# Slot rounds: two products of 256 columns into an unused bank, between the candidate's product and the reset gate's

## The edit

In each of the 48 units TensorE gets two more products between the candidate's product and the wait for its copy. Each multiplies 256 columns of the hidden weights by the identity, as a float32 product, and writes the first half of bank 3, which nothing reads in these rounds. No semaphore is added or moved.

```diff
-    query_bank, score_bank = banks[1][:, HS:], banks[4]
+    query_bank, score_bank, spare_bank = banks[1][:, HS:], banks[4], banks[3][:, 0:HS]
...
                 pe.matmul(hn_bank, hh_w[:, 2, :], sl, start=True, stop=True).then_inc(hn_ready, 1)
+                for _ in range(2):
+                    pe.matmul(spare_bank, ident[:, :], hh_w[:, 0:2, :].rearrange("p g c -> p (g c)"), start=True, stop=True)
                 pe.wait_ge(hn_kept, u + 1)
                 pe.matmul(r_bank, hh_w[:, 0, :], sl, start=True, stop=False)
```

## The computation

```python
def gru_cell(x, h, wih, whh, bih, bhh):
    gx = x @ wih.T + bih
    gh = h @ whh.T + bhh
    xr, xz, xn = jnp.split(gx, 3, axis=-1)
    hr, hz, hn = jnp.split(gh, 3, axis=-1)
    r = jax.nn.sigmoid(xr + hr)
    z = jax.nn.sigmoid(xz + hz)
    n = jnp.tanh(xn + r * hn)
    return (1.0 - z) * n + z * h
Pn = rmsnorm(P, input_norm_w)
k_proj = Pn @ Wk.T
v_proj = Pn @ Wv.T
for _ in range(NUM_ITERS):
    sn = rmsnorm(slots, slot_norm_w)
    q_proj = sn @ Wq.T
    scores = jnp.einsum('bkd,bmd->bkm', q_proj, k_proj) * SCALE
    attn = jax.nn.softmax(scores, axis=-2)
    attn = attn / (jnp.sum(attn, axis=-1, keepdims=True) + EPS)
    updates = jnp.einsum('bkm,bmd->bkd', attn, v_proj)
    slots = gru_cell(updates, slots, gru_wih, gru_whh, gru_bih, gru_bhh)
return slots
```

## The kernel as it stood

| | |
|---|---|
| median of 3 runs | 2722.15 us (2721.63 to 2723.72) |
| the profiled execution's own time | 2726.19 us |
| its span in the profile | 2723.2 us |
| granted TensorE clock, mean over the span | 0.942 |
| PE (TensorE matmul) busy | 2452.9 us, 90% |
| DVE (VectorE) busy | 1627.0 us, 60% |
| ACT (ScalarE) busy | 1117.5 us, 41% |
| POOL (GpSimd) busy | 729.5 us, 27% |

### Its profile

The page is one execution under the profiler, slowest core; times in us unless marked ns, Lnnn a source line. Parts: engine busy times, 40 slices in busy tenths (PEclk is TensorE's granted clock), DMA queues, the critical chain, the costliest instruction groups (busy, mean ns, idle before and its releaser), DMA issues. The chain is left out here.

```text
span 2723.2 us, 80429 instructions
## 1 busy us (share of the span) xinstructions
PE 2452.9 (90%) x32396; PEld 1900.6 (70%) x32396; DVE 1627.0 (60%) x4015; ACT 1117.5 (41%) x2893; POOL 729.5 (27%) x1567
## 2 busy tenths in 40 slices
PE   6999999989999999999999999785688888768988
PEld 4888888873446899999999999432455556543644
DVE  2777777756885444444444444174577777775954
ACT  2878787861001223223222222311444444434556
POOL 0777777740000000000000000000654444403620
PEclk7999999999999999999999999797888888887989
DMA  2111111116000000000000000103333333300000
GB/s 77 36 33 31 32 31 32 32 44 189 1 1 7 7 14 9 9 9 14 9 9 15 9 9 7 41 1 89 113 94 95 94 94 103 85 1 8 3 9 31
DMA packets 74025, 104.02 MB, mean 38 GB/s; under 512 B 5384, under 2 KB 62992, under 8 KB 72720
## 3 DMA queue, kind: packets, MB, share of 16 engines
q1 hardware_dynamic: 73744, 99.80, 12.4%
HBM read 91.00 MB, written 8.65 MB: 37 GB/s over the span
## 5 line engine op out<-in xcount | busy, mean ns | idle before, releaser
L982 ACT COPY a_v_sb<-banks 128x512 f32<-128x512 f32 x256 | 169.1, 661 | 546.5 <-PE banks L909 546.5
L998 DVE SCALAR_TENSOR_TENSOR a_q_sb<-banks,a_ks_sb 128x512 f32<-128x512 f32 x256 | 177.1, 692 | 266.9 <-PE banks L909 266.9
L909 PE MATMUL banks<-a_xnc_sb,xT_sb 128*64 128x128 f32 x4096 | 269.8, 274 | 7.3 <-DMA a_xnc_sb<-a_xn 6.7
L909 PE MATMUL banks<-a_xnc_sb,a_wv_sb 128*64 128x128 f32 x4096 | 268.6, 273 | 0.0
L1088 POOL COPY e_share_sb<-e_weight_sb 128x32 f32<-128x32 f32 (+1 forms) x8 | 1.6, 212 | 989.1 <-SPq L1043 921.9
L952 PE MATMUL banks<-a_out_sb,a_wo_sb 64*128 64x128 f32 x4096 | 261.2, 278 | 0.9 <-DVE a_xc_sb L1019 0.9
L952 PEld LDWEIGHTS banks<-a_out_sb,a_wo_sb 64*128 64x128 f32 x4096 | 238.1, 188 | 9.2 <-DVE a_out_sb L1008 1.0
L909 PEld LDWEIGHTS banks<-a_xnc_sb,xT_sb 128*64 128x64 f32 x4096 | 233.4, 138 | 9.9 <-issue 8.2
L909 PEld LDWEIGHTS banks<-a_xnc_sb,a_wv_sb 128*64 128x64 f32 x4096 | 233.9, 137 | 0.0
L786 PE MATMUL banks<-a_xn_sb,a_wk_sb 128*64 128x512 f32 x1024 | 221.7, 596 | 2.4 <-PEq L97 2.4
L803 DVE SCALAR_TENSOR_TENSOR a_acc_sb<-banks,a_acc_sb 128x512 f32<-128x512 f32 x248 | 171.6, 692 | 41.5 <-PE banks L786 41.5
(11 more groups left out here) (292 smaller groups left out, 5023.6 us busy)
## 6 DMA issues: line engine op xcount, KB each, us to landing
s_keysT_sb<-ctxT SPq DMA_DIRECT2D x32, 516.0 KB
s_row_rstd_sb<-s_key_rows SPq DMA_DIRECT2D x32, 516.0 KB, 10.2
x_raw_sb<-ctx SPq DMA_DIRECT2D x128, 128.0 KB, 2.1
s_raw_sb<-ctx SPq DMA_DIRECT2D x32, 510.0 KB
a_wo_sb<-a_wo SPq DMA_DIRECT2D x2, 2048.0 KB, 32.8
xT_sb<-xT SPq DMA_DIRECT2D x1, 2048.0 KB, 7.8
a_wk_sb<-a_wk SPq DMA_DIRECT2D x1, 2048.0 KB, 10.0
a_x<-xT_sb SPq DMA_DIRECT2D x1, 2048.0 KB, 14.6
```

Source lines behind the costliest of these rows:

```text
L909: last = pe.matmul(bank[r * LD:(r + 1) * LD, i * LN:(i + 1) * LN], w[:, h * LD:(h + 1) * LD], xnc[k][:, r, :], start=True, stop=True)
L982: act.copy(v[:, :, g * HB:(g + 1) * HB], v_bank[g % 2][:, :].rearrange("p (h n) -> p n h", n=LN)).then_inc(v_kept, 1)
L998: dve.scalar_tensor_tensor(q[:, :, g * HB:(g + 1) * HB], q_bank[g % 2][:, :].rearrange("p (h n) -> p n h", n=LN), 0.0, sums, ALU.max, ALU. ...
```

## Timing with the edit

Change in run time: -0.87%.

| | before | after |
|---|---|---|
| median | 2721.89 us (4 runs) | 2697.49 us (4 runs, 2697.08 to 2700.99) |
| span of the profiled execution | 2723.2 us | 2695.8 us |
| mean granted clock of the span | 0.942 | 0.954 |
| from the first unit's L1692 to the last unit's | 505.4 us | 482.4 us |

The ratio, taken from the means of the runs, is 0.9913, with a 95% interval of 0.9896 to 0.9930. By the medians the kernel is faster by 24.4 us. In the two profiled executions 23.0 us of the 27.4 us between the spans lie in the slot rounds; the rest lies in stages whose code is the same.

A forecast was written before the change was run, and what follows sets the result against it. TensorE was taken as busiest in the slot rounds, where unit follows unit. Cost 0; gain 64 us less 12 us, three quarters of the remaining 52 us, 39 us: 2683 us, range 2662 to 2722 us 8 times in 10.

The forecast's parts named there:

- That the products cost nothing: Slot rounds, wait for the candidate's copy: two added products take 0.86 us, fit into 1.2 us, path cost about zero.
- The way to a slower kernel: Rival, chance of slower 0.12: products at low clock take 1.73 us, overrun the wait about 0.8 us in half the units, 2741 us.
- That filling this wait is what helps: Slot rounds: TensorE idles 1.2 us per wait for ScalarE's copy of the candidate's product; filling it may keep the clock up.
- the ceiling of the sum: Slot rounds: 47 units at full clock, 9.40 us each against 10.77 us on average, would give 64 us.
- 12 us for the slots waits: Taken off the 64 us: nine units wait for the slots, where the clock can still fall.
- The share of three quarters: Part counted of the remaining 52 us, as short waits before the mixes stay; gives 39 us.
- What was left, and where: Nine units' waits for the slots, up to 1.5 us, are not shortened by products and can still let the clock fall.

## Looking back

### Why the prediction was right, and its size too large

The prediction said faster, 2683 us. The kernel went from 2721.89 to 2697.49 us.

**The main cause.** The two products keep TensorE's clock at 2.4 GHz in stretches where it used to drop to 1.2 GHz. In the slot rounds the mean granted clock went from 0.88 to 0.94, that is from 117 us to 53 us at 1.2 GHz, and the rounds from 505.4 to 482.4 us. With the products cut to 16 columns each, everything else the same, the kernel took 2723.31 us against 2724.38 us for the kernel before on that chip, at clock 0.88. With one product it took 2710.24 us at 0.91. The section "What's actually happening" of the page TensorE: Matmul & The Clock Gate of the Trainium skill says that the throttled state is the default and that activity releases it. These three kernels agree: more columns streamed, less time at 1.2 GHz.

**That the products cost nothing: right.** The prediction put 0.86 us of work into a wait of 1.2 us. After the change the wait is 0.35 us in a common unit, the reset gate's product starts 1.80 us after the candidate's as before, and a unit at full clock takes 9.33 us with and without the products. The way to a slower kernel, products at 1.2 GHz that overrun the wait, did not come about: 3 of their 192 passes ran at the low clock, and the median pass took 379 ns, the same as the candidate's own. The prediction also overpriced it. By its own terms the overrun is 1.73 less 1.2, about 0.5 us and not 0.8 us, which in half of the units makes 13 us and a kernel of 2735 us, not 2741 us.

**That filling this wait is what helps: wrong as a reason, though it led to the right sign.** The prediction pointed to the wait for the candidate's copy as what lets the clock fall. With the same two products put behind this wait, so that its 1.21 us stay idle, the clock of the rounds was 0.98 and the kernel took 2706.66 us, still 18 us faster than before. With the products of 16 columns the wait shrank from 57.8 to 41.4 us in all, and the clock stayed at 0.88. So the length of this wait does not decide. In both kernels with two products of 256 columns the clock rose, wherever beside the wait these stood. The wait is the place where this work is free: behind it a unit takes 9.90 us, in it 9.33 us.

**The size: the ceiling of the sum was too high.** The prediction took 9.40 us for every unit at full clock, so 64 us over 47 units, took off 12 us for the slots waits, and counted three quarters of the 52 us left, 39 us. Measured in the rounds: 23.0 us. The term that was mis-sized is the 64 us. With two further products ahead of the slots wait in one unit of six the rounds ran at clock 0.98, and they took 473.7 us, 31.7 us less than before, and not 47 x 9.40 = 442 us. There 15 us were left at 1.2 GHz, so by an estimate at most 8 us more could come from the clock. Most of the difference is waits that no clock shortens: in that run the first unit takes 16.5 us and the one that waits for GpSimd's keys 14.5 us (part of both at the low clock), five units that wait for the slots take 11.2 to 11.7 us, and in three of the groups most units take 10.0 us, with a wait for VectorE's attention weights. The trace of before showed some of this: its units at full clock took 9.32 to 10.13 us.

**The share of three quarters: not confirmed.** Its reason was that short waits before the mixes would still let the clock fall. Of the seven falls after the change one, in the last unit of the fourth group, came behind waits of 0.35, 0.61 and 0.34 us alone. Five came at the slots wait, for which the prediction had taken off its 12 us already, and one in the first unit. That 23.0 us are 0.73 of the 31.7 us is luck, since the 31.7 us hold the slots waits and the share was meant without them.

**What was left, and where: right.** The prediction said that the slots wait stays and can still let the clock fall. After the change the clock fell in the second unit of five of the eight groups, at that wait (1.28 us in one of them, a unit of 13.17 us). With products ahead of it too, the same unit took 11.17 us, the five together 10.4 us less, near the 12 us taken off, and the rounds came down from 482.4 to 473.7 us.

**Short waits are enough.** The section "A second HAM failure mode: psum-queue depth-cycling" of the same page of the Trainium skill tells of a kernel whose short idle times between groups of matmuls made the clock go up and down, with a cost in throughput. This case agrees: before the change the waits of TensorE for the candidate's copy were of about 1.2 us, the longest of 1.9 us, those for the slots of up to 1.5 us, and the clock fell 20 times in the slot rounds.

What stays open is why the products behind the wait held the clock even at the slots wait (0.98 over the rounds), where those in the wait did not (0.94). In the five second units they leave 0.42 to 0.99 us of the slots wait in place of 1.28 to 1.49 us, and they stand nearer to it. Which of the two counts was not tried.

### What to carry to other kernels

Where the profile shows TensorE's granted clock falling in a stage that TensorE bounds, look for a wait that something else sets, and put products without a reader into it, sized to end before the wait does; they need real columns, as products of 16 columns did nothing. Take the ceiling of the gain from units of every kind at full clock, the first, the waiting and the common ones, and not from one common unit alone. If no wait is long enough, products on the path can still pay: here 0.57 us in each 9.9 us was less than the low clock had cost.

### What the runs showed of the hardware

The work that the trace books as busy did not tell whether the clock would hold. The kernel with products of 16 columns has TensorE busy for 427.8 of 507.1 us at clock 0.88, the one with products behind the wait 398.4 of 492.0 us at 0.98. Some of the first figure is the low clock itself, as the same passes are booked longer at it (1.52 us for the 24 passes of a mix, 0.87 us at full clock).

Products behind the wait cost 0.57 us a unit on the path where two products follow each other at 0.86 us. The reset gate's product, the query's and the mean square's then start 0.43 us apart (at 2085.76, 2086.19 and 2086.62), where straight after a wait, in the kernel after, the same two steps take 0.63 and 0.54 us (1980.29, 1980.92, 1981.46). So part of the cost comes back in the products right behind it.
